# Moving graph 1's q/k projection, its bf16 splits and its masks to other places in a two-layer graph attention kernel

## The edit

Graph 1's x columns are loaded by a transfer of their own, ahead of the second part of graph 0's first adjacency half. TensorE projects graph 1's q and k right after scores row 0; ScalarE copies them out before its first exp. ScalarE, not GpSimd, writes the middle bf16 part, after the exps of steps 1 and 2. GpSimd makes the row masks in the order 0, 2, 3, 1, with the first subtractions after row 0 and the last ones before row 1. Graph 1's zero masks are made by GpSimd, right before the signed masks that it makes from them. Several of graph 0's output steps move by one or two slots, and the maxima of graph 0's rows (L1235) to steps 9, 11, 13, 15.

```diff
--- before.py
+++ after.py
@@ -56,13 +56,19 @@
 
     SLOTS = STEPS + 16
 
-    O_ROWS_AT = ((18, 18), (22, 22), (28, 28), (STEPS, STEPS + 3))
-    NORMALISE_AT = (19, 23, 29)
-    COLUMNS_AT = (20, 24, 30, STEPS + 4)
-    OUT_AT = (22, 26, STEPS, STEPS + 5)
-    STATS_AT = (23, 27, STEPS, STEPS + 5)
-    X1_AT = (24, 28, STEPS + 3)
+    O_ROWS_AT = ((19, 19), (22, 22), (28, 28), (STEPS, STEPS + 3))
+    NORMALISE_AT = (20, 23, 29)
+    COLUMNS_AT = (22, 25, 30, STEPS + 4)
+    OUT_AT = (23, 26, STEPS, STEPS + 5)
+    STATS_AT = (24, 27, STEPS, STEPS + 5)
+    X1_AT = (25, 28, STEPS + 3)
     GATHER_AT = (26, 27, 29, 31)
+
+    MIDDLE_AT = (1, 2)
+    V_AT = 6
+
+    MASK_ORDER = (0, 2, 3, 1)
+    MASKED_BY = tuple(MASK_ORDER.index(j) for j in range(4))
 
     ONEHOT_AT = (21, 23, 28, STEPS)
 
@@ -242,6 +248,9 @@
         k_f32 = sem("k_f32")
         q_high = sem("q_high")
         k_high = sem("k_high")
+        below_high = [sem(f"below_high{a}") for a in range(2)]
+        middle = [sem(f"middle{a}") for a in range(2)]
+        cols_ld = sem("cols_ld")
         v_sb = sem("v_sb")
         parts = sem("parts")
 
@@ -658,8 +667,9 @@
                 sp.dma_start(A[b][:], adj[b].rearrange("(t p) n -> p t n", p=P)).then_inc(adj_ld[b], 16)
             sp.dma_start(early_in[:], early).then_inc(early_ld, 16)
             sp.dma_start(RAW[0][:, 0, 0:N], adjT[0, 0][:, 0:N]).then_inc(first_ld, 16)
+            sp.dma_start(xT[1], late[:, 0:N]).then_inc(cols_ld, 16)
             sp.dma_start(RAW[0][:, 0, N:2 * N], adjT[0, 0][:, N:2 * N]).then_inc(adjT_ld[0][0], 16)
-            sp.dma_start(late_in[:], late).then_inc(late_ld, 16)
+            sp.dma_start(late_in[:, N:], late[:, N:]).then_inc(late_ld, 16)
             load_columns(0, 1)
             sp.dma_start(fpw, folds[:, 1]).then_inc(fpw_ld, 16)
             sp.dma_start(fcT, folds[:, 0]).then_inc(fold_ld, 16)
@@ -889,32 +899,30 @@
             pe.wait_ge(eye_bf, 1)
             pe.wait_ge(q_even, 1)
             scores_row(0)
+
+            pe.wait_ge(cols_ld, 16)
+            mm(O_BANK[:], wqT, xT[1]).then_inc(q_ps, 1)
+
+            pe.wait_ge(q_odd, 1)
+            mm(M_BANK[0], wkT, xT[1]).then_inc(k_ps, 1)
             for r in range(ROWS_0):
                 if r < ROWS_0 - 1:
                     mask_row(r + 1)
-                    if r + 1 == NT:
-
-                        pe.wait_ge(q_odd, 1)
                     scores_row(r + 1)
                 else:
                     scores(FIRST)
                 if r == 0:
 
                     pe.wait_ge(late_ld, 16)
-                    pe.wait_ge(q_odd, 1)
+                    pe.wait_ge(k_high, 1)
                     project_v(0, M_BANK[0])
-                    mm(O_BANK[:], wqT, xT[1]).then_inc(q_ps, 1)
                 if r == 1:
 
+                    pe.wait_ge(q_high, 1)
                     pe.wait_ge(v_sb, 1)
-                    mm(M_BANK[0], wkT, xT[1]).then_inc(k_ps, 1)
-
-                    pe.wait_ge(q_high, 1)
                 if r:
                     values_row(r - 1)
-                if r == 3:
-
-                    pe.wait_ge(k_high, 1)
+                if r == 2:
                     project_v(1, M_BANK[0])
                 if r == 5:
 
@@ -1009,6 +1017,11 @@
                 nc.scalar.copy(RES[:, 1, :], src)
                 nc.scalar.copy(SPL[:, 1, 0, :], src).then_inc(k_high, 1)
 
+            def middle_part(a):
+
+                act.wait_ge(below_high[a], 1)
+                nc.scalar.copy(SPL[:, a, 1, :], RES[:, a, :]).then_inc(middle[a], 1)
+
             def copy_v(b, src):
 
                 act.wait_ge(v_ps, b + 1)
@@ -1026,6 +1039,8 @@
 
             act.wait_ge(q_even, 1)
             nc.scalar.activation(QM[1][:], M_BANK[0], ACT.Copy, scale=pmask[:, 1:2]).then_inc(q_odd, 1)
+            high_q(O_BANK[:])
+            high_k(M_BANK[0])
             for s in range(SLOTS):
                 if s == 10:
 
@@ -1052,10 +1067,9 @@
                                              ACT.Exp).then_inc(exped, 1)
                 if s == 1:
                     copy_v(0, M_BANK[0])
-                    high_q(O_BANK[:])
-                if s == 3:
-                    high_k(M_BANK[0])
-                if s == 8:
+                if s in MIDDLE_AT:
+                    middle_part(MIDDLE_AT.index(s))
+                if s == V_AT:
                     copy_v(1, M_BANK[0])
                 for b, at in ((0, 18), (1, 26)):
                     if s == at:
@@ -1192,7 +1206,7 @@
                 g, j = row(r)
                 if r > 1 and p == 0:
 
-                    dve.wait_ge(masked[0], j + 1)
+                    dve.wait_ge(masked[0], MASKED_BY[j] + 1)
                 if r >= NT and p == 0:
 
                     dve.wait_ge(valued if r == 2 * NT - 1 else row_valued, 1 if r == 2 * NT - 1 else r - NT + 1)
@@ -1333,12 +1347,8 @@
                 if k == 1:
                     for j in range(TH_):
                         zero_edges(0, 1, j * N, N)
-                if k == 6:
-                    zero_edges(1, 0, 0, NT * HALF)
-                if k == 9:
-                    zero_edges(1, 1, 0, NT * HALF)
-                if k >= 12:
-                    largest(0, k - 12)
+                if k in (9, 11, 13, 15):
+                    largest(0, (k - 9) // 2)
             for s in range(FIRST, SLOTS):
                 if s < STEPS:
                     bias(s)
@@ -1391,6 +1401,12 @@
                     last = G_.tensor_tensor(ATM[b][:, to:to + n], RAW[b][:, half, a:a + n], ZB[b][:, half, a:a + n], op)
                 last.then_inc(masked[b], 1)
 
+            def own_zeros(b, half, a, n):
+
+                pool.wait_ge(adjT_ld[b][half], 16)
+                G_.tensor_scalar(ZB[b][:, half, a:a + n], RAW[b][:, half, a:a + n], 0.0, -BIG, ALU.is_equal, ALU.mult)
+                pool.drain()
+
             def masks_row(j):
 
                 pool.wait_ge(zeros[0], j + 1)
@@ -1398,16 +1414,17 @@
 
             def masks_half(half):
 
-                pool.wait_ge(zeros[1], half + 1)
+                own_zeros(1, half, 0, NT * HALF)
                 masks(1, half, 0, NT * HALF, half)
 
-            def split(a):
+            def less_high(a):
 
                 pool.wait_ge((q_high, k_high)[a], 1)
-                G_.tensor_tensor(RES[:, a, :], RES[:, a, :], SPL[:, a, 0, :], ALU.subtract)
-                pool.drain()
-                G_.tensor_scalar(SPL[:, a, 1, :], RES[:, a, :], 1.0, 0.0, ALU.mult, ALU.add)
-                pool.drain()
+                G_.tensor_tensor(RES[:, a, :], RES[:, a, :], SPL[:, a, 0, :], ALU.subtract).then_inc(below_high[a], 1)
+
+            def low_part(a):
+
+                pool.wait_ge(middle[a], 1)
                 G_.tensor_tensor(SPL[:, a, 2, :], RES[:, a, :], SPL[:, a, 1, :], ALU.subtract).then_inc(parts, 1)
 
             def below_largest(b, half):
@@ -1469,10 +1486,14 @@
                 G_.tensor_scalar(flat3(XH[b][:, rows, :]), flat3(X1[b][:, rows, :]), 2.0, 1.0, ALU.mult,
                                  ALU.add).then_inc(x1_half, 1)
 
-            for j in range(NT):
-                masks_row(j)
-            split(0)
-            split(1)
+            masks_row(0)
+            less_high(0)
+            less_high(1)
+            masks_row(2)
+            masks_row(3)
+            low_part(0)
+            low_part(1)
+            masks_row(1)
             masks_half(0)
             masks_half(1)
             fold_bias()
```

## The computation

```python
# L0: multi-head attention with an edge bias, 8 heads of 16
q, k, v = h @ W_q.T, h @ W_k.T, h @ W_v.T          # h: 512 x 128 per graph
scores = q k^T / sqrt(HD) + edge * W_e[head]
scores = where(adj != 0, scores, -inf)
x = layernorm(x + (softmax(scores) @ v) @ W_o.T)
# L1: second graph attention whose mask is (1 - adj) * -1e9, so that the largest edge decides
feat = x @ fc_w + fc_b
masked = leaky_relu(q' + k'^T + (1 - adj) * NEG)
x = layernorm(x + sigmoid((softmax(masked) @ feat) @ fp_w + fp_b + x))
```

## The kernel as it stood

| | before |
|---|---|
| profiled execution, slowest core's time | 99.45 us |
| span of its slowest core, core 1 | 97.7 us |
| spans of the eight cores | 90.4 to 97.7 us |
| PE busy | 75.8 us (78%) |
| DVE (VectorE) busy | 69.6 us (71%) |
| POOL (GpSimd) busy | 57.3 us (59%) |
| ACT (ScalarE) busy | 54.2 us (56%) |
| chain: DMA QK<-qk_parts | 7.1% of the span |
| chain: DMA qk_parts<-SPL | 4.8% of the span |

### One profiled run, no edit

How to read it: one execution, slowest core, us unless ns; L and a number is a source line. 1 busy time by engine, 2 the same in 40 slices (tenths; PEclk the granted TensorE clock), 3 DMA queues, 4 the chain that set the end, 5 groups by cost and what they waited for, 6 DMA issues and landing times.

```text
span 97.7 us, 1595 instructions; the slowest of 8 cores (90.4 to 97.7 us)
## 1 busy us (share of the span) xinstructions
PE 75.8 (78%) x516; PEld 42.5 (44%) x516; DVE 69.6 (71%) x155; ACT 54.2 (56%) x78; POOL 57.3 (59%) x75
## 2 busy tenths in 40 slices
PE   5975799959659965999987944999959999997000
PEld 5941262113303431972854622365614657865000
DVE  3605899969999999205699999716794388699630
ACT  6032278973888565414476985965197774214510
POOL 6504989988999997020069945436509454343820
PEclk9999999999999999555599996559999999999965
DMA  1999999807656799710000000000000000000053
GB/s 11 309 275 277 351 277 315 292 20 256 224 188 136 179 240 250 210 49 1 0 0 0 0 0 3 7 3 0 0 0 0 0 3 7 0 0 0 0 149 86
DMA packets 6284, 10.06 MB, mean 103 GB/s; under 512 B 384, under 2 KB 3840, under 8 KB 6272
## 3 DMA queue, kind: packets, MB, share of 16 engines
q1 hardware_dynamic: 5744, 9.65, 33.7%
q10 hardware_dynamic: 528, 0.26, 0.9%
HBM read 7.81 MB, written 2.10 MB: 101 GB/s over the span
## 4 chain that ended last, share of the span: by engine, by line
PE 21%; DMA 16%; POOL 15%; DVE 15%; issue 12%; POOLq 7%; DVEq 4%; ACT 3%; SPq 1%
PE scores L598 8%; DMA QK<-qk_parts 7%; DVE TE L1226 5%; DMA qk_parts<-SPL 5%; DMA early_in<-early 4%; POOL ATM L1391 4%; PE shared L598 4%; PE outputs L775 3%; PE outputs L740 3%; DVE TE L1204 3%; DVE MX L1235 3%; POOL RAW L1423 2%; DVEq L1316 2%; POOL SPL L1411 2%; POOLq L1408 2%
## 5 line engine op out<-in xcount | busy, mean ns | idle before, releaser
L1051 ACT ACTIVATE TE<-TE 128x1024 f32<-128x1024 f32 (+1 forms) x33 | 33.5, 1034 | 18.5 <-DVE TE L1226 9.3
L1226 DVE SCALAR_TENSOR_TENSOR TE<-ATM,early_in,scores 128x1024 f32<-128x1024 f32 (+1 forms) x17 | 20.4, 1213 | 10.6 <-PE scores L598 10.5
L1391 POOL TENSOR_TENSOR ATM<-RAW,ZB 128x512 f32<-128x512 f32 (+1 forms) x12 | 18.2, 1549 | 5.3 <-DVE ZB L1187 5.3
L1204 DVE SCALAR_TENSOR_TENSOR TE<-ATM,early_in,scores 128x512 f32<-128x512 f32 x24 | 16.4, 737 | 1.2 <-PE scores L724 1.0
L598 PE MATMUL scores<-QK 96*128 96x256 bf16 x64 | 12.0, 320 | 4.0 <-DMA QK<-qk_parts 2.0
L724 PE MATMUL scores<-QM,KF 32*128 32x512 f32 x64 | 9.1, 637 | 5.0 <-DVE TE L1204 3.2
L598 PEld LDWEIGHTS scores<-QK 96*128 96x128 bf16 x64 | 6.6, 115 | 10.4 <-DVE TE L1226 5.6
L775 PE MATMUL outputs<-TE,V 128*32 128x256 f32 x128 | 9.7, 433 | 0.0
L740 PE MATMUL outputs<-TE,V 128*32 128x512 f32 x64 | 9.5, 671 | 0.0
L598 PE MATMUL scores<-RAW,X 128*128 128x256 f32 (+1 forms) x24 | 8.1, 459 | 1.4 <-ACT X L1083 1.2
L1423 POOL TENSOR_TENSOR RAW<-RAW,RM 128x1024 f32<-128x1024 f32 x2 | 4.7, 2362 | 5.7 <-ACT RM L1064 5.7
(11 more groups left out here) (145 smaller groups left out, 126.8 us busy)
## 6 DMA issues: line engine op xcount, KB each, us to landing
A<-adj SPq DMA_DIRECT2D x2, 1024.0 KB, 14.1
RAW<-adjT SPq DMA_DIRECT2D x3, 512.0 KB, 12.3
QK<-qk_parts SPq DMA_DIRECT2D x4, 384.0 KB, 6.7
fold_in<-folds SPq DMA_DIRECT2D x2, 512.0 KB, 10.3
qk_parts<-SPL SPq DMA_DIRECT2D x2, 384.0 KB, 3.0
late_in<-late SPq DMA_DIRECT2D x1, 582.0 KB, 8.0
RAW<-adjT SPq DMA_DIRECT2D x2, 256.0 KB, 4.4
qk_parts<-SPL SPq DMA_DIRECT2D x2, 256.0 KB, 3.7
```

Of the source, the lines that this page charges most:

```text
L1051: nc.scalar.activation(TE[s % RING][:, e * n:(e + 1) * n], TE[s % RING][:, e * n:(e + 1) * n], ACT.Exp).then_inc(exped, 1)
L1204: last = nc.vector.scalar_tensor_tensor(TE[k % RING][:, e * N:(e + 1) * N], edges, we[:, h:h + 1], scores_of(k)[:, e, :], ALU.mult, ALU.add)
L1226: nc.vector.scalar_tensor_tensor(TE[k % RING][:, e * n:(e + 1) * n], ATM[1][:, bass.ds(signs[h] + half * NT * HALF + e * n, n)], we[:, h:h ...
L1391: last = G_.tensor_tensor(ATM[b][:, to:to + n], RAW[b][:, half, a:a + n], ZB[b][:, half, a:a + n], op)
```

## A guess before measuring

It took the late stack of bf16 parts, with half clock behind it, to bound the slowest core, and VectorE graph 0's rows on a core with its stack in time. 99.4 - 6.2 - 2.3 + 0.9 = 91.8 us, between 89.3 and 95.0.

## Timing with the edit

The edit saved 5.8% of the run time.

The changed kernel takes 93.54 us (median of four, 92.95 to 98.76) against 99.30 us (98.86 to 101.68). The ratio is 0.942, with a 95% interval of 0.934 to 0.950. The 98.76 us is an execution in which the four cores of one die ran at a granted clock of 0.79 to 0.87 and the other four at 0.96 to 0.98; the ratio leaves it out.

What follows compares the result with a forecast made beforehand.

Steps and rivals of the forecast that it cites:

- The wait costs by the clock: Slowest core, start of graph 1: TensorE stands 1.96 us for the stack of bf16 parts, then works at half clock.
- The term for the wait and the clock, 6.2 us: Scores of graph 1: an earlier stack of bf16 parts saves 6.2 us of the 7.2 us between two cores.
- the three terms of the prediction: Whole kernel: 6.2 us off for stack and clock, 2.3 us off for VectorE's zero masks, 0.9 us added.
- VectorE's earlier start: VectorE at graph 1: without its two zero masks it starts about 2 us earlier; the sum takes off 2.3, adds 0.9.
- The relief: VectorE in graph 0's rows: it loses graph 1's two zero masks, 1.60 + 0.68 = 2.28 us.
- 0.9 us against the relief: Graph 0: 0.9 us added in the sum; the text names about 0.5 us of row 1 scores behind two projections.
- busy without a gap up to 38 us: Graph 0's rows, on a core whose stack comes in time: VectorE bounds them, with no gap up to 38 us.
- GpSimd gains the zero masks, but its masks are ready in time: GpSimd, graph 1: it takes over the zero masks, yet its masks are ready before the steps reading them; no price given.
- a lower clock elsewhere: Stack and clock term: 6.2 us taken of the 7.2 us between cores, as some lower clock will fall elsewhere.
- the prediction had it near 34: Stack of bf16 parts: store and read in the chain end near 34 us, before TensorE asks, with parts near 21.6 us.

## Review

### Why the prediction held, and which terms were mis-sized

**The main cause.** In the kernel before, the scores of graph 1 wait for bf16 parts that go through DRAM. In the profiled execution four of the eight cores had to wait, 1.08 to 1.96 us. On three of these TensorE then ran at half clock, on the slowest (core 1) at 0.50 from 39 to 49 us, and that core took 97.7 us where the four that did not wait took 90.4 to 91.3. The change makes the parts 3.1 us earlier (21.96 instead of 25.05 us), and no core of the profiled execution waits. With the splits put back behind all of GpSimd's masks, and the rest of the change kept, the kernel took 100.18 us instead of 93.54, TensorE waited 1.8 to 4.2 us on all eight cores, and the granted clock fell to 0.50 on all eight. The parts were 2.4 us later there than in the kernel before, so 6.6 us is more than the early splits give. Nearer to it is the kernel before with only its zero masks moved to GpSimd, whose splits stand in their old place: 97.96 us, 4.4 us above the changed kernel, on another chip and with the output steps in their old slots.

**The wait costs by the clock: right, but the wait alone does not decide it.** The prediction read the 7.2 us between the slowest and a quick core as a short wait plus the half clock behind it. With eight matmuls that compute nothing that is used (1.89 us) ahead of the wait in the kernel before, the stack came as late on one core (37.65 us), the clock stayed at 1.00 from 33 to 53 us on all eight, and the time was 95.94 us, where the kernel before took up to 99.53 us. The Trainium skill, "TensorE: Matmul & The Clock Gate", section "What's actually happening", says that the clock is gated by how busy the engine has been. On the slowest core the trace agrees with it, 1.00 before the wait of 1.96 us and 0.59 and then 0.50 behind it. Other cores show that a wait and a lower clock do not always go together. In the same execution of the kernel before, core 4 (TensorE's timeline and a stretch) waited 1.70 us and kept the full clock up to 53 us:

```profile
37.38 0.61 PE L598 MATMUL scores<-QK 96*128 96x256 bf16 x4 [1.70 <-DMA QK<-qk_parts]
```

```profile
38.00:43.00 5.00, 5.00 (x43) 3.05 (x44) 2.87 (x3) 2.52 (x5) 1.34 (x5) 1.00 0.56 196
```

It still took 93.8 us, with a clock of 0.77 and 0.67 later, from 53 to 65 us. And when the changed kernel ran again, three cores that did not wait for the stack, and whose TensorE had been busy without a gap for about ten microseconds, fell to between 0.66 and 0.69 from 38 to 43 us. What decides on which core the clock falls is open.

**The term for the wait and the clock, 6.2 us: nearly right, perhaps up to 1.5 us too large.** The core that had been the slowest lost 6.5 us by all parts of the change together, where the three terms of the prediction came to 7.6. The four cores that had not waited lost 0.0, 1.1, 1.1 and 1.8 us, which is the part that comes without the wait; by an estimate from these, 4.7 to 6.5 us are left for the wait and the clock.

**VectorE's earlier start, about 2 us by the text and 2.3 less 0.9 in the sum: mis-sized.** VectorE's start measured 1.2 us earlier on core 1 (38.46 to 37.24 us) and the same on core 2 (38.19 to 36.97 us). The net of the sum, 1.4 us, was close, and that was in part luck, as both of its terms were too small. The relief by itself is bigger: with the zero masks put back on VectorE, graph 1 starts 2.3 to 4.1 us later, core by core, and 2.3 to 2.9 on the three cores whose clock stayed full. The early projections and copies take 0.8 to 2.5 us of it away: with the early projections and splits alone, zero masks and output steps as in the kernel before, it started at 39.4 to 40.6 us instead of 38.1 to 38.5. In that kernel the scores of row 1 stand behind two projections, the zero masks took 0.90 and 1.89 us instead of 1.60 and 0.68, and on the five cores that started latest (40.5 to 40.6 us) the clock had fallen between 30 and 36 us. The prediction had 0.9 us against the relief, and 0.5 us of it in words. It also called VectorE busy without a gap up to 38 us on a quick core; there were gaps of 0.36, 0.83 and 0.20 us, the last at 30.5 us.

**"GpSimd gains the zero masks, but its masks are ready in time": half right.** No step of graph 1 waited for its masks. But the prediction gave the moved operation no price, and GpSimd needs 3.64 us for each where VectorE needed 0.68 to 1.60. The folded bias behind them came 6.4 us later on the slowest core (45.2 instead of 38.8 us), TensorE waited 1.02 us for it and 0.21 us for what follows it, and the clock fell to 0.87 and 0.79 from 43 to 53 us on that core. Four cores kept the full clock from 43 to 53 us and ended at 88.6 to 89.8 us; the four whose clock fell there ended at 90.2 to 91.2 us. These 1 to 2 us on the slowest core are the size of what is missing between 91.8 and 93.54 us; the prediction had allowed 1.0 us for a lower clock elsewhere (7.2 less 6.2). That it is the wait for the folded bias which lowers the clock is likely and not shown. For it: with the zero masks back on VectorE, with the early splits alone, and in the kernel before with the eight idle matmuls, no core waited for the folded bias and all 24 kept a clock of 1.00 from 43 to 53 us; with the zero masks on GpSimd and nothing else, seven of eight waited 1.21 to 2.56 us for it and the clock fell on all seven. Against it: in the changed kernel all eight waited 1.00 to 1.03 us, and only four fell.

**Not foreseen: the two halves need each other.** With the early splits alone the kernel took 96.32 us and with the zero masks on GpSimd alone 97.96 us, where the kernel before had medians of 97.19 and 97.28 us on the same two chips. Together they gave 93.60 us on the first of these. The spread of the kernel before on either chip, 93.59 to 99.53 us, is wider than what each half did, so each by itself is unclear; the 3.6 us of both together are clear, as all executions of the changed kernel there (up to 93.95 us) were at the bottom of it. The early splits alone end the wait but start graph 1 on VectorE at 39.4 to 40.6 us instead of 38.1 to 38.5. The relief alone starts it at 36.2 to 37.3 us, and six cores then wait up to 1.57 us for the stack, which lands at 33.7 to 36.1 us there. Each removes one limit and runs into the other.

**What the gain is.** The quickest executions of the kernel before took 93.59 and 93.71 us, as much as the changed kernel takes each time (93.07 to 93.95 us in four executions on one chip). In its longer ones one to three cores were late, the latest at a clock of 0.89 to 0.93. No trace was kept of those. By the one profiled execution it is the race between the stack and TensorE that such a core loses, and in two profiled executions of the changed kernel one core of sixteen waited, 0.35 us, for a stack that landed at 35.8 us, where the prediction had it near 34. So the size of the gain depends on how often a core was late before: medians fell by 5.8 us on the chip of the result and by 3.6 us on another. The prediction started from 99.42 us, a median of three long executions, and had no term for this.

### What to carry to other kernels

When cores that run the same program differ by several per cent, look on the slowest for a wait of one or two microseconds on a transfer with a lower clock behind it: a little slack there can be worth more than the wait. Price an elementwise operation on the engine that is to get it by a row of the same operation and type there, and follow what stands behind it in that engine's order. Test two halves of a change apart before one is dropped: here the medians moved by 0.9 us down and 0.7 us up with one half each, and by 3.6 us down with both.

### What the runs showed of the hardware that was not expected

GpSimd took 3.64 us for a comparison with zero and a multiplication of 128x1024 from f32 to bf16, twice in each of the kernels that had it. A two-input addition of 128x1024 took it 2.13 us, and its multiplication and addition of a constant, 128x512 from f32 to bf16, 0.62 us. The Trainium skill, "GPSIMD Engine Reference", section "4.1 Engine selection", calls one-input operations roughly line-rate on GpSimd; here it took over five times VectorE's shortest 0.68 us, and the measurement decides for this form.

VectorE's zero mask of the same shape took between 0.68 and 1.89 us. With the masks put back on VectorE, on one core its second began at 27.84 us and ended at 29.73 us, where GpSimd's operation ended at 29.18 us, and GpSimd's next one began at 29.81 us. The Trainium skill, "SBUF — State Buffer", section "Who interferes with whom", says that the two engines share a pair of ports under an exclusive lock, which VectorE's two-port modes take as well, so that the later one waits for the whole of the other's instruction. These times agree with it about: VectorE's mask ended 0.55 us behind GpSimd's operation, near the 0.68 us that it takes when it is quickest. GpSimd's next one waits for that mask.
